# Moving two residual adds into the second layer norm's loop on VectorE

**Profiler page.** The page is one execution under the profiler, slowest core; times in us unless marked ns, Lnnn a source line. Parts: engine busy times, 40 slices in busy tenths (PEclk is TensorE's granted clock), DMA queues, the critical chain, the costliest instruction groups (busy, mean ns, idle before and its releaser), DMA issues.

```text
span 550.1 us, 4763 instructions; the slowest of 8 cores (531.7 to 550.1 us)
## 1 busy us (share of the span) xinstructions
PE 417.9 (76%) x1540; PEld 151.0 (27%) x1540; DVE 237.7 (43%) x356; ACT 114.0 (21%) x179; POOL 102.0 (19%) x76
## 2 busy tenths in 40 slices
PE   1335499724979997595899997685989997857994
PEld 0101144201323442131223442121324442312331
DVE  0453443325565433345365443473455344742221
ACT  2120011710232126100222107100241026102200
POOL 5000012306300223073000123072000212500000
PEclk9955799955889999776879999896979999958788
DMA  7999992470000003600300002700300000003003
GB/s 118 212 168 157 159 162 39 101 130 0 0 2 0 1 1 96 134 1 0 154 0 1 1 1 82 147 0 1 152 1 1 1 0 1 1 0 152 2 0 152
DMA packets 18231, 32.06 MB, mean 58 GB/s; under 512 B 656, under 2 KB 4752, under 8 KB 18208
## 3 DMA queue, kind: packets, MB, share of 16 engines
q0 software_dynamic: 9584, 14.98, 18.1%
q1 hardware_dynamic: 8624, 16.79, 9.5%
HBM read 38.35 MB, written 8.39 MB: 85 GB/s over the span
## 4 chain that ended last, share of the span: by engine, by line
PE 58%; DMA 17%; DVE 15%; issue 4%; ACT 2%; another core or an unknown queue 2%; POOL 1%; DVEq 0%; ACTq 0%; POOLq 0%
PE ps_kv L414 10%; PE ps_a L433 9%; PE ps_q L482 9%; DMA xbf<-xT 9%; PE ps_kv L718 8%; DMA wq_bf<-wqT 8%; PE ps_a L825 7%; PE ps_a L718 3%; DVE hbf L591 3%; DVE rows L235 2%; DVE y_sb L588 2%; PE ps_q L288 2%; DVE rows L655 2%; PE ps_kv L825 2%
## 5 line engine op out<-in xcount | busy, mean ns | idle before, releaser
L505 POOL TENSOR_TENSOR x_sb<-x_sb,y_sb 128x512 f32<-128x512 f32 x32 | 40.5, 1265 | 291.4 <-DVE y_sb L493 291.3
L414 PE MATMUL ps_kv<-hbf,wq_bf 128*128 128x512 bf16 x256 | 67.6, 393 | 18.1 <-DVE hbf L872 8.4
L433 PE MATMUL ps_a<-hbf,wq_bf 128*128 128x512 bf16 x256 | 62.1, 387 | 5.2 <-DVE wq_bf L199 5.2
L482 PE MATMUL ps_q<-hbf,wq_bf 128*128 128x512 bf16 x256 | 59.2, 379 | 0.0
L456 DVE TENSOR_TENSOR_SCAN y_sb<-asig,carry,ps_kv 128x512 f32<-128x512 f32 x24 | 30.7, 1280 | 62.6 <-ACT asig L445 62.6
L718 PE MATMUL ps_kv<-hbf,w_bf 128*128 128x512 bf16 x192 | 49.8, 414 | 3.2 <-DVE x_sb L839 3.2
L445 ACT ACTIVATE asig<-ps_a 128x512 f32<-128x512 f32 x32 | 19.1, 597 | 159.0 <-PE ps_a L433 159.0
L288 PE MATMUL ps_q<-xbf,statc 128*1 128x512 bf16 x32 | 14.4, 624 | 37.5 <-DMA xbf<-xT 37.5
L414 PEld LDWEIGHTS ps_kv<-hbf,wq_bf 128*128 128x128 bf16 x256 | 25.5, 100 | 56.8 <-issue 31.8
L825 PE MATMUL ps_a<-h1g,w_bf 128*128 128x512 bf16 x128 | 38.9, 458 | 0.0
L433 PEld LDWEIGHTS ps_a<-hbf,wq_bf 128*128 128x128 bf16 x256 | 25.1, 99 | 36.4 <-issue 7.7
(11 more groups left out here) (82 smaller groups left out, 403.9 us busy)
## 6 DMA issues: line engine op xcount, KB each, us to landing
x_sb<-xT SPq DMA_DIRECT2D x4, 2048.0 KB, 13.9
outT<-x_sb SPq DMA_DIRECT2D x4, 2048.0 KB, 6.6
wq_bf<-wqT POOLq DMA_DIRECT2D x3, 2048.0 KB, 41.6
xbf<-xT POOLq DMA_DIRECT2D x3, 1024.0 KB, 17.1
w_bf<-w1p POOLq DMA_DIRECT2D x1, 2048.0 KB, 66.4
w_bf<-w2p POOLq DMA_DIRECT2D x1, 2048.0 KB, 78.4
xbf<-xT POOLq DMA_DIRECT2D x2, 512.0 KB, 12.0
wg_bf<-wgp POOLq DMA_DIRECT2D x1, 256.0 KB, 78.3
```

The lines of the kernel that those rows point to most:

```text
L414: ii = tensor.matmul(ps_kv[:, j % 2, :], wq_bf[:, k, (8 + j) * 128:(9 + j) * 128], hbf[:, k, :], start=(k == 0), stop=(k == KC - 1))
L433: ii = tensor.matmul(ps_a[:, j % 2, :], wq_bf[:, k, (16 + j) * 128:(17 + j) * 128], hbf[:, k, :], start=(k == 0), stop=(k == KC - 1))
L482: ii = tensor.matmul(ps_q[:, j % 2, :], wq_bf[:, k, j * 128:(j + 1) * 128], hbf[:, k, :], start=(k == 0), stop=(k == KC - 1))
L505: ii = gpsimd.tensor_tensor(x2buf(c)[:, j, :], x_sb[:, j, :], y_sb[:, j, :], ALU.add)
```

**Timings so far.**

| what | value |
|---|---|
| time, median of 2 runs | 565.83 us (546.62 and 585.04) |
| profiled execution, its own time | 551.65 us |
| its span, slowest core (core 3) | 550.1 us |
| spans of the 8 cores | 531.7 to 550.1 us |
| busy: TensorE, VectorE, ScalarE, GpSimd | 417.9, 237.7, 114.0, 102.0 us |
| mean granted TensorE clock, core 3 | 0.862 |
| chain that ended last: TensorE, DMA, VectorE | 58%, 17%, 15% |

**Task.**

```python
h = layernorm(x)                       # no scale, no shift, eps 1e-5
q, kv, a = split(rmsnorm(h, gamma) @ w_qkva.T, 3)
y = scan(y[t] = sigmoid(a[t]) * y[t-1] + kv[t])
x = x + q * y
z = layernorm(x)
gate = softmax(z @ Wg + bg)            # 8 experts, all of them used
out = sum_e gate[e] * (relu(z @ W1[e] + b1[e]) @ W2[e] + b2[e])
return x + out
```

**Patch.** In chunks 1 to 3 the two VectorE adds for blocks 2 and 3 of the previous chunk no longer stand ahead of the second layer norm. The add of block 2 comes after the normalizing of block 1, and the add of block 3 after that of block 3. TensorE's, ScalarE's and GpSimd's orders are as before.

```diff
-        def emitLn2(c):
+        def emitLn2(c, outs_c=None):
             K = ck[c]
             init(K, "ln2k")
             NDVE = 5
...
                     s_dve.inc(ii)
                 on("vector", _ln2)
                 rec_i(K["ln2k"], k, s_dve)
+                if outs_c is not None and k in (1, 3):
+                    emitOuts(outs_c, [2 if k == 1 else 3])
...
                 emitRep2(c)
                 if c > 0:
                     emitY2grp(c - 1, [2, 3], c)
-                    emitOuts(c - 1, [2, 3])
-                emitLn2(c)
+                emitLn2(c, outs_c=(c - 1 if c > 0 else None))
                 if c > 0:
                     emitY2grp(c - 1, [4, 5], c)
                     emitOuts(c - 1, [4, 5])
```

**Estimate beforehand.** The prediction took a chain binding TensorE and VectorE to each other as the bound, with VectorE's two waits to be filled. Gains of 2.8 + 3.1 + 3.1 = 9 us took 550 us to 541 us, range 530 to 554.

**After the run.** The kernel now needs 1.7% less time.

| | before | after |
|---|---|---|
| time, median of all runs | 550.54 us (10 runs) | 540.14 us (11 runs) |
| ratio of the comparable runs | 1 | 0.9832 (95%: 0.9792 to 0.9873) |
| profiled execution, its own time | 551.65 us | 541.16 us |
| its span, slowest core | 550.1 us (core 3) | 539.6 us (core 6) |
| spans of the 8 cores | 531.7 to 550.1 us | 527.1 to 539.6 us |

The kernel became faster by 1.7%, about 9 us (7.0 to 11.4). In some executions the cores of one die run at a lower clock and the kernel takes longer; ratios, and the gains worked out from them, leave these out, so they differ from the quotient of the medians. VectorE, ScalarE and GpSimd are as busy as before. (TensorE's record has 30 matmuls fewer, 1510 of 1540; the kernel issues as many as before, and records are missing, so its 8.0 us less can't be read as a gain.)

The account below looks back on a forecast made before the run.

Parts of the forecast that it names:

- 2.8 us from chunk 1: Chunk 1: five blocks normalized by 245.1 us; TensorE's eight score matmuls then end at 248.5 instead of 251.3.
- 3.1 us each from chunks 2 and 3: Chunk 2: VectorE done 2.2 us earlier, last four score matmuls 0.9 us instead of 1.77; chunk 3 taken as chunk 2.
- Where TensorE sets the end: Chunk 1: VectorE's last block five microseconds earlier, but TensorE's blocks 4 and 5 last until 246.7, so 2.8 us gained.
- the prediction's sum for chunk 2: Chunk 2, VectorE from 358.8: copies 1.4, five blocks 6.95, two adds 1.4 us, ending at 368.5 instead of 370.8.
- The clock's part: Last four score matmuls of chunks 2 and 3: without the idle spell at full clock, 0.9 us instead of 1.77.
- What was said to stay: After the scores: the five microseconds of the softmax sum stay, in series with scores and expert blocks 6 and 7.
- the gain would pass 2%: Behind the idle spell: if its shortening also kept the clock up there; faster by over 2% had chance 0.25.
- The way it could have gone slower: Blocks 4, 5 and first expert product: denser TensorE work costs the full clock, 570 us; slower by over 2%, chance 0.04.
- The 9.6 us a chunk of that rival: TensorE's blocks 4 and 5 and first expert product at full clock, doubled three times, less 9, giving 570 us.
- An expectation that was off: Forecast for moving only block 3's add: 2.0 to 2.5 us a chunk, 6 to 7.5 in all, 542 to 543 us.

**Why the prediction was right.**

The cause of the gain is that VectorE, which executes in order, no longer waits for two expert products (blocks 2 and 3 of the previous chunk) ahead of normalized blocks that don't need them, so that TensorE no longer waits for these blocks ahead of the gate's scores. TensorE's wait for them in chunks 1 to 3 was 7.2 us on every core and fell to 0.3 to 1.3 us (0.3 on core 3). With the adds left in their old place, but fed from a tile that was ready so that they needn't wait, the kernel became 8.7 us faster (5.3 to 12.0), as with the change itself (9.2 us, 0.9832 of the time before): the wait cost the time, not the adds or their place.

- **The terms.** The prediction expected 2.8 us from chunk 1 and 3.1 us each from chunks 2 and 3, 9 us in all, and 541 us; the median is 540.14. Over all cores the stretch from the replicated mean to the scores' end became shorter by 3.6, 1.6 and 2.9 us in the three chunks, 8.1 in all, and what follows it, up to the last add of the previous chunk, by another 1.1 us. The split by chunk is off because it hangs on which cores had TensorE at half clock in blocks 2 and 3 of the previous chunk. At like clock a chunk gains 2.8 us at full clock (13.6 to 10.8) and 3.1 us at half clock (16.0 to 12.9). In the profile after, chunk 2 had half clock there on three cores, in the one before on none, which is why its gain looks small.
- **Where TensorE sets the end.** The prediction said that VectorE would gain 5 us in chunk 1, where TensorE was at half clock, and that only 2.8 of them would show, since TensorE has its own blocks 4 and 5 until then. So it is at half clock: VectorE's last block came some 5 us earlier (14.9 to 9.7 us from the replicating matmul), TensorE ended block 5 only after 11.1, and the scores ended 1.7 us behind that. At full clock TensorE ends block 5 after 8.5 us and VectorE its last block after 9.6, so VectorE still sets the end, as the prediction's sum for chunk 2 had it: it said 2.2 us earlier, and 2.3 were measured.
- **The clock's part.** This term was too large. The prediction took 0.9 us for the last four score matmuls in chunks 2 and 3; in one chunk it was 0.7 (1.77 to 1.04 us), and over all passages at full clock 0.5. With eight filler matmuls ahead of the scores in the old order, which keep the wait for the last block and leave the score matmuls at clock 1.00, the scores ended 0.5 us earlier at full clock (13.1 against 13.6), and the kernel gained 3.2 us (0.8 to 5.7). So of the 2.8 us of a chunk at full clock some 0.5 us is the clock and 2.3 us the order. The prediction put the matmul of the softmax sum at nothing; it also runs at the better clock (0.37 us against 0.59), 0.2 us a chunk. That the sum of 9 us was met so closely is in part luck: the clock's term was 0.4 us too large in two chunks, and the softmax sum's matmul and the 0.4 us that came behind it were missing.
- **What was said to stay.** The serial stretch of exponential, sum and reciprocal stays: 14.9 us over three chunks before, 14.2 after. The prediction said that the gain would pass 2% if the clock also stayed up behind that stretch. It didn't: expert block 6, the first behind it, took 4.0 us before and 3.9 after, where a block at full clock takes 2.15.
- **The way it could have gone slower.** The prediction feared that denser TensorE work would cost the full clock. On the whole it did not: the mean granted clock of the cores is 0.862 to 0.880 before and 0.865 to 0.888 after. But of the 24 passages, 7 had blocks 2 and 3 below full clock before and 11 after, and in chunk 2 none before and 5 after. With one profile of each kernel, that may be chance or an effect of the change; it was not settled. (The 9.6 us a chunk of that rival are blocks 4 and 5, 4.3 us, and the first 24 matmuls of the first expert product, 5.3 us, and not the whole product.)
- **An expectation that was off.** With only the later of the two adds moved the kernel gained 4.0 us (2.0 to 5.9), not 6 to 7.5; the stretch itself gave 5.9 us, and each chunk the 2.1 to 2.6 us that were expected. Why the whole kernel gained less stays open. The time alone would not have told this cause from another.

The Trainium skill says (PSUM — Partial Sum Buffer, section "Engine vs sequencer instructions") that ScalarE's, VectorE's and GpSimd's queues are strictly first in, first out. The trace agrees: before, VectorE stood idle 2.66 and 2.45 us ahead of the two adds in chunk 1 with the normalizing's inputs ready at 236.7 us, and after the change it began to normalize at 237.19, right behind the copies.

**What to carry to other kernels.**

Where an in-order engine has a result to fetch from a slower engine, look at what stands behind it in the queue: if that is ready earlier and someone waits for it, put it first, and the fetch at the moment when its input arrives. The gain is not how much earlier the engine is done, but how much earlier its consumer can go on: compare with the consumer's own work up to then, and stop when that is the limit. Look too at what else the consumer needs of the fetch: with both adds put behind all the normalizing, VectorE's blocks were ready 1.3 us earlier still, but at full clock the scores waited 0.7 us for the add that frees their PSUM bank and ended 0.3 us later. The wait of the consumer in the trace (7.2 us over three chunks, 2.4 a chunk) is a first measure of the gain and not a bound: a chunk gained 2.8 us at full clock, where the clock behind the removed idle spell comes on top, and 3.1 at half clock.

**What the runs showed of the hardware.**

- TensorE's clock in the same instructions of the same program differs from core to core and chunk to chunk: in the profile after, block 3 of the previous chunk ended 4.2 us behind the replicating matmul in 13 passages and up to 7.0 us behind it in the others. Means by chunk over one profile are therefore compared only after sorting by clock. The busy time by stretch on core 3 after the change, chunk 1, shows the step from one level to the other within TensorE's unbroken work (0.56 is 1.2 GHz for most of the stretch, 1.00 is 2.4 GHz):

```profile
235.90:239.50 3.60, 3.60 (x10) 1.08 (x9) 3.31 (x6) 0.00 (x0) 1.93 (x2) 0.56 0.00 0
239.50:245.80 6.30, 6.30 (x29) 2.41 (x29) 5.64 (x10) 0.00 (x0) 6.01 (x6) 1.00 0.01 1
```

- Such a spell delays the scores about as much in either order: by 2.4 us before (13.6 to 16.0) and by 2.1 after (10.8 to 12.9). In the old order it reaches them through VectorE, which waits for the slow blocks, in the new one through TensorE's own blocks. What makes a core have the lower clock there was not tried.
- Eight score matmuls at clock 1.00 took 2.37 us of TensorE's busy time when they came in four pieces with waits between (0.59, 0.38, 0.38 and 1.02 us, chunk 1 of core 3 before), and 1.89 us as one group after. So an interrupted group loses time beside the waits; the ends of matmuls are modelled in the profile, so the size is rough.
